# Graph attention in split single precision: the projection as seven products of half the size

**Trace summary.** The page is one execution under the profiler, slowest core; times in us unless marked ns, Lnnn a source line. Parts: engine busy times, 40 slices in busy tenths (PEclk is TensorE's granted clock), DMA queues, the critical chain, the costliest instruction groups (busy, mean ns, idle before and its releaser), DMA issues.

```text
span 153.1 us, 2169 instructions; the slowest of 8 cores (150.1 to 153.1 us)
## 1 busy us (share of the span) xinstructions
PE 146.4 (96%) x652; PEld 121.3 (79%) x652; DVE 98.2 (64%) x160; ACT 60.5 (40%) x100; POOL 19.1 (12%) x42
## 2 busy tenths in 40 slices
PE   6999999999999999999999999999999999999960
PEld 6988888888888887888888888888888888888840
DVE  0475779999156996967779779864246347428432
ACT  3155765896235371251632536931302210212001
POOL 2000000000000003030300300000031431440721
PEclk9998888999999999999999999888899999999999
DMA  4899980052000000440624408300002232321021
GB/s 130 171 282 273 280 238 2 2 178 96 4 0 0 0 0 0 135 146 0 173 101 133 141 4 215 59 0 2 0 0 74 101 105 75 131 71 68 36 101 68
DMA packets 6587, 13.77 MB, mean 90 GB/s; under 512 B 688, under 2 KB 1200, under 8 KB 6576
## 3 DMA queue, kind: packets, MB, share of 16 engines
q1 hardware_dynamic: 6432, 13.50, 29.6%
q10 hardware_dynamic: 144, 0.13, 0.3%
HBM read 11.53 MB, written 2.10 MB: 89 GB/s over the span
## 4 chain that ended last, share of the span: by engine, by line
PE 96%; DVE 1%; issue 0%; ACT 0%; POOL 0%; DVEq 0%; ACTq 0%; POOLq 0%
PE ps L283 28%; PE ps L284 28%; PE ps L285 28%; PE ps L300 3%; PE ps L334 2%; PE ps L310 2%; PE ps L307 2%; PE ps L348 1%; PE ps L353 1%; PE ps L341 1%; DVE stats L803 0%; DVE xt_raw L929 0%; ACT xt_raw L651 0%; POOL filler_bits L943 0%; PE ps L463 0%
## 5 line engine op out<-in xcount | busy, mean ns | idle before, releaser
L284 PE MATMUL ps<-b_lo,b_hi 128*128 128x512 f32 x64 | 25.5, 398 | 0.0
L283 PE MATMUL ps<-b_hi 128*128 128x512 f32 x64 | 25.5, 398 | 0.0
L285 PE MATMUL ps<-b_hi,b_lo 128*128 128x512 f32 x64 | 25.5, 398 | 0.0
L769 DVE TENSOR_TENSOR b_lo<-probs,b_hi 128x1024 fp32r<-128x1024 f32 x8 | 9.8, 1225 | 16.1 <-ACT b_hi L557 16.1
L557 ACT CAST b_hi<-probs 128x1024 fp32r<-128x1024 f32 x8 | 8.4, 1051 | 22.6 <-PE ps L285 22.6
L958 POOL TENSOR_TENSOR probs<-xt_raw,probs 128x512 f32<-128x512 f32 x4 | 5.2, 1302 | 78.9 <-ACT probs L530 78.9
L283 PEld LDWEIGHTS ps<-b_hi 128*128 128x128 f32 x64 | 12.4, 194 | 2.6
L285 PEld LDWEIGHTS ps<-b_hi,b_lo 128*128 128x128 f32 x64 | 12.4, 194 | 2.6
L284 PEld LDWEIGHTS ps<-b_lo,b_hi 128*128 128x128 f32 x64 | 12.4, 194 | 2.6
L284 PE MATMUL ps<-xt_lo,a_hi 128*128 128x512 f32 x32 | 13.0, 407 | 0.0
L285 PE MATMUL ps<-xt_hi,a_lo 128*128 128x512 f32 x32 | 13.0, 407 | 0.0
(11 more groups left out here) (97 smaller groups left out, 259.9 us busy)
## 6 DMA issues: line engine op xcount, KB each, us to landing
xt_raw<-adj_t SPq DMA_DIRECT2D x8, 512.0 KB, 3.4
xt_raw<-x_t SPq DMA_DIRECT2D x8, 256.0 KB, 10.6
xt_raw<-x SPq DMA_DIRECT2D x8, 256.0 KB, 2.8
out<-xt_raw SPq DMA_DIRECT2D x8, 256.0 KB, 2.1
probs<-wk_t SPq DMA_DIRECT2D x4, 256.0 KB, 5.9
probs<-w SPq DMA_DIRECT2D x1, 1024.0 KB, 12.6
probs<-wq_t SPq DMA_DIRECT2D x2, 256.0 KB, 7.2
probs<-wq_t SPq DMA_DIRECT2D x3, 128.0 KB, 5.9
```

The costliest lines, as they stand in the source:

```text
L283: pe.matmul(dst, left[0], right[0], start=first, stop=False, skip_group_check=onto)
L284: pe.matmul(dst, left[0], right[1], start=False, stop=False, skip_group_check=onto)
L285: return pe.matmul(dst, left[1], right[0], start=False, stop=last, skip_group_check=onto)
L769: nc.vector.tensor_tensor(p_lo[:, n % 2, :, :], probs[:, :, tile(n)], p_hi[:, n % 2, :, :].bitcast(F32), ALU.subtract).then_inc(p_split, 1)
```

**Timings so far.**

| | before |
|---|---|
| median of 3 runs | 152.96 us (152.93 to 153.16) |
| the profiled execution: its time / the span of the slowest core | 154.44 us / 153.1 us |
| busy: TensorE / VectorE / ScalarE / GpSimd | 96% / 64% / 40% / 12% |
| chain that ended last | TensorE 96%, VectorE 1%, the others 0% |
| TensorE instructions | 652, of them 50 of the warm-up |

**Reference program.**

```python
output = x @ weight
q, k   = x @ wq, x @ wk
alpha  = maximum(q @ k.T, 0) * (adj != 0)     # 1024 x 1024
alpha  = softmax(alpha, axis=0)               # over the rows of q, for each row of k
x      = layernorm(x + alpha @ output)
```

**Patch.** The projection itself is written as seven products of half the size (two output tiles, two blocks of the inner dimension, 512 columns), with sums of a's blocks as the one operand and the x^T blocks and sums s, which the groups use as well, as the other. T3 comes out of PSUM directly; T1, T2 and T4 are formed by three pairs of sums in place of four. Products are summed onto copies in PSUM: ScalarE copies P1 (`copy_p1`) and P6 is added to it by TensorE, so that `form_p1_p6`, `form_c21` and GpSimd's sum go. Three tiles of V stand ahead of the projection, two behind it, three behind the groups. w is loaded and split block by block between the blocks of x^T. Two of the four splits of the second half of x^T stand behind the sums of T2 on VectorE. The first rows of x are loaded in the second group and not behind the groups. The lower row block is masked in two halves.

```diff
-            for t in range(KT):
-                pe.wait_ge(a_split, t + 1)
-                pe.wait_ge(xt_split, t + 1)
-                for e in range(KT):
-                    mm = passes(q_ps[0][e], (a_hi[:, t, tile(e)], a_lo[:, t, tile(e)]),
-                                (xt_hi[:, t, half(0)], xt_lo[:, t, half(0)]), t == 0, t == KT - 1)
...
-            for m in range(EARLY - 1):
-                make_v(m)
-            for e in range(KT):
...
-                    mm = passes(q_ps[1][e], (a_hi[:, t, tile(e)], a_lo[:, t, tile(e)]),
-                                (xt_hi[:, t, half(1)], xt_lo[:, t, half(1)]), t == 0, t == KT - 1)
...
-            make_v(EARLY - 1)
+            for k in range(KT):
+                pe.wait_ge(xt_split, k + 1)
+                pe.wait_ge(w_split, k + 1)
+                for m in range(FRONT):
+                    mm = v_tile(m, k)
...
+            def q_product(dst, r, c, onto, done):
+                if c == 0:
+                    pe.wait_ge(a_split, a_split_count(r))
+                hi, lo = a_operand(r)
+                for k in range(KH):
+                    if c == 0 and r in (T1, T2, T3, R22):
+                        pe.wait_ge(s_split, {T1: 0, T2: 1, T3: 2, R22: 3}[r] * KH + k + 1)
+                    mm = passes(dst[c], (hi[:, k, tile(c)], lo[:, k, tile(c)]), x_block(r, k),
+                                k == 0 and not onto, k == KH - 1, onto)
+                mm.then_inc(done, 1)
+            q_product(q11_ps, R11, 0, False, q_p1_done)
+            pe.wait_ge(v_stored, 1)
+            q_product(q11_ps, R11, 1, False, q_p1_done)
+            for c in range(KH):
+                pe.wait_ge(q_p1_stored, c + 1)
+                q_product(q11_ps, R21, c, True, q11_done)
+            for c in range(KH):
+                pe.wait_ge(v_stored, c + 2)
+                q_product(q_t3_ps, T1, c, False, q_p5_done)
+            for c in range(KH):
+                pe.wait_ge(q_p5_added, c + 1)
+                q_product(q22_ps, T2, c, True, q_p6_done)
+            pe.wait_ge(xt_split, KT + KH)
+            for c in range(KH):
+                q_product(q_t3_ps, T4, c, True, q_t3_done)
+            for c in range(KH):
+                pe.wait_ge(q_p6_copied, c + 1)
+                q_product(q22_ps, T3, c, True, q22_done)
+            for c in range(KH):
+                q_product(q12_ps, R22, c, True, q12_done)
+            pe.wait_ge(b_split, b_lo_count(R11, 0))
+            pe.wait_ge(t_summed, t_count(T2, 0))
+            make_v(FRONT)
...
+            make_v(FRONT + 1)
...
-                pe.wait_ge(p1_stored, i + 1)
+                pe.wait_ge(p1_copied, i + 1)
+                block_product(sum3, T2, True, p6_done)
                 block_product(sum1, R21, True, c11_done)
-                pe.wait_ge(p1_p6_done, i + 1)
+                pe.wait_ge(e_stored, i + 1)
                 block_product(sum3, T3, True, p67_done)
```

VectorE's order from the last split of the weights to the groups:

```diff
             split_xt(0, 0)
+            split_w(0)
             split_xt(1, 0)
-            split_a(0)
+            split_w(1)
+            split_a(R11)
             split_xt(2, 0)
-            split_a(1)
+            split_w(2)
+            split_a(R21)
+            split_a(R22)
             split_xt(3, 0)
-            split_a(2)
-            split_a(3)
...
+            split_w(3)
+            sum_x(1)
+            sum_a(T1)
+            sum_a(T3)
+            sum_a(T2)
+            sum_a(T4)
+            split_a_sum(T1)
+            split_s(1, 0)
+            split_s(1, 1)
+            sum_x(2)
+            split_a_sum(T2)
+            split_s(2, 0)
+            add_q_p5(0)
+            split_s(2, 1)
+            add_q_p5(1)
+            split_a_sum(T4)
+            split_xt(2, 1)
+            split_xt(3, 1)
+            sum_x(3)
+            split_a_sum(T3)
+            split_s(3, 0)
+            split_s(3, 1)
+            sum_x(4)
+            split_s(4, 0)
+            split_s(4, 1)
             split_b(R11, 0)
+            form_t(T2, 0)
             split_b(R11, 1)
+            form_t(T2, 1)
+            split_xt(0, 1)
+            split_xt(1, 1)
+            form_t(T1, 0)
+            form_t(T1, 1)
+            split_b(T1, 0)
+            split_b(T1, 1)
+            split_b(R22, 0)
+            split_b(T3, 0)
...
```

More of the change, by code:

```diff
@@ L28, in graph_attention_layernorm @@
     PAIRS = MT // 2
-    EARLY = 4
+    FRONT = 3
+    EARLY = 5
     MIX = 4
@@ L87, in graph_attention_layernorm @@
         v_raw = sb("v_raw", [P, EARLY, D], F32)
-        p1 = [rows[:, i % 2, :] for i in range(PAIRS)]
         least = sb("least", [P, MT], F32)
@@ L104, in graph_attention_layernorm @@
         a_ps = [ps[:, t, :] for t in range(KT)]
[L105 to L108, removed]
+        q11_ps = [ps[:, bank, :] for bank in (7, 4)]
+        q_t3_ps = [ps[:, bank, :] for bank in (5, 6)]
+        q22_ps = [ps[:, bank, :] for bank in (0, 1)]
+        q12_ps = [ps[:, bank, :] for bank in (2, 3)]
+        v_ps = [ps[:, bank, :] for bank in (4, 5, 6, 7, 4, 7, 4, 5)]
+        group_ps = [[ps[:, bank, :] for bank in ((5, 6, 0), (1, 2, 3))[g % 2]] for g in range(PAIRS)]
+        mix_ps = [ps[:, (6, 0, 1, 2)[n % MIX], :] for n in range(MT)]
         warm_ready = sem("warm_ready")
@@ L114, in graph_attention_layernorm @@
         wk_loaded = [sem(f"wk_loaded{k}") for k in range(KT)]
-        w_loaded = sem("w_loaded")
+        w_loaded = [sem(f"w_loaded{k}") for k in range(KT)]
         xt_loaded = [sem(f"xt_loaded{i}") for i in range(KT * NH)]
@@ L129, in graph_attention_layernorm @@
         a_hi_done = sem("a_hi_done")
+        a12_stored = sem("a12_stored")
+        a_summed = sem("a_summed")
+        at_hi_done = sem("at_hi_done")
         a_split = sem("a_split")
-        q_done = sem("q_done")
-        q_stored = sem("q_stored")
+        q_p1_done = sem("q_p1_done")
+        q_p1_stored = sem("q_p1_stored")
+        q11_stored = sem("q11_stored")
+        q11_done = sem("q11_done")
+        q_p5_done = sem("q_p5_done")
+        q_p5_added = sem("q_p5_added")
+        q_p6_done = sem("q_p6_done")
+        q_p6_copied = sem("q_p6_copied")
+        q_t3_done = sem("q_t3_done")
+        q22_done = sem("q22_done")
+        q12_done = sem("q12_done")
         s_summed = sem("s_summed")
@@ new lines, in a_operand, with a_sum, a_block @@
+        def a_operand(r):
+            if r in (R11, R21, R22, T1):
+                at = (R11, R21, R22, T1).index(r)
+                pair = a_hi[:, at, :], a_lo[:, at, :]
+            else:
+                at = {T2: 7 + T2, T3: 7 + T4, T4: 7 + T3}[r]
+                pair = b_hi[:, at, :], b_lo[:, at, :]
+            return [part.rearrange("p (k e) -> p k e", k=KH) for part in pair]
+        def a_sum(r):
+            return blocks[:, 12 + r - T1, :].rearrange("p (k e) -> p k e", k=KH)
+        def a_block(i, j):
+            return ps[:, i * KH:(i + 1) * KH, (left, right)[j]]
@@ L214, in c_place, with a_split_count @@
+        a_split_order = [R11, R21, R22, T1, T2, T4, T3]
+        a_sum_order = [T1, T3, T2, T4]
+        def a_split_count(r):
+            return a_split_order.index(r) + 1
         def c_place(g, i, j):
             return probs[:, i * PAIRS + g, half(j)]
[L219 to L222, removed]
@@ L225, in t_count, with b_hi_count, b_lo_count @@
+        xt_order = [(k, 0) for k in range(KT)] + [(2, 1), (3, 1), (0, 1), (1, 1)]
         def t_count(r, c):
             return t_order.index((r, c)) + 1
+        def b_hi_count(r, c):
+            return b_hi_order.index((r, c)) + 1
+        def b_lo_count(r, c):
+            return b_lo_order.index((r, c)) + 1
         m_order = [m for i in range(PAIRS) for m in (i, PAIRS + i)]
@@ L243, in _ @@
                     sp.dma_start(wqk_raw[:, 2 * k, :], wq_t[tile(k), :]).then_inc(wq_loaded[k], DMA)
[L244 to L248, removed]
+            for k in range(KT):
+                sp.dma_start(xt_raw[:, k, half(0)], x_t[tile(k), half(0)]).then_inc(xt_loaded[k], DMA)
+                sp.dma_start(w_raw[:, k, :], w[tile(k), :]).then_inc(w_loaded[k], DMA)
+            for k in (0, 2, 1, 3):
+                sp.dma_start(xt_raw[:, k, half(1)], x_t[tile(k), half(1)]).then_inc(xt_loaded[KT + k], DMA)
             sp.wait_ge(xt_split, KT * NH)
@@ L258, in _ @@
                     sp.dma_start(graph[:, slot, :], adj_t[tile(slot * PAIRS + i), :]).then_inc(graph_loaded[slot], DMA)
-            sp.wait_ge(c21_done, PAIRS)
-            for n in range(XS):
-                sp.dma_start(rows[:, n, :], x[tile(n), :]).then_inc(rows_loaded[n], DMA)
+                if i == 1:
+                    for n in range(XS):
+                        sp.dma_start(rows[:, n, :], x[tile(n), :]).then_inc(rows_loaded[n], DMA)
             for n in range(MT):
@@ L285, in passes, with v_tile @@
                 return pe.matmul(dst, left[1], right[0], start=False, stop=last, skip_group_check=onto)
+            def v_tile(m, k):
+                return passes(v_ps[m], (xt_hi[:, k, tile(m)], xt_lo[:, k, tile(m)]),
```

(252 more changed lines are left out.)

112 lines of the change are left out of this document (37 added, 75 removed).

**Forecast.** The prediction took TensorE to bound the kernel: 152.96 us, less 2.7 us for twelve passes saved, plus 0.4 us for new waits, gives 150.6 us, with a range of 149.7 to 152.3 us.

**Effect.** New time over old: 0.9864, so faster.

The kernel takes 150.94 us (150.84 to 151.00, 4 runs) after the change and 153.05 us (152.93 to 153.16, 4 runs) before it: a ratio of 0.9864, with an interval of 0.9848 to 0.9879. That is 2.11 us less. The forecast was 150.6 us, from 149.7 to 152.3 us.

The account below looks back on a forecast made before the run.

Parts of the forecast that it names:

- TensorE alone sets the end: Whole kernel: TensorE's share of the chain of waits is 96%, so only passes taken away or pauses put in move the end.
- Twelve passes at 0.227 us: Projection: it falls from 96 passes to 84, V and the groups keep theirs, which saves 2.7 us.
- TensorE has no pause before: Kernel before, between warm-up and last row block: the list of waits names no pause of TensorE.
- the new waits: Projection and group 0: operands ready just as TensorE comes, least to spare at three places; some 0.4 us lost in all.
- The two late splits of x^T: Projection's T4: its two late splits on VectorE are among the operands with least to spare, within the 0.4 us.
- The sum onto T2: Projection's T2: its onto-sum is among the operands with least to spare, within the 0.4 us.
- the first group's T3: Group 0: T3 is among the operands with least to spare, within the 0.4 us.
- ScalarE's copies have a product of six passes to hide behind: Within the groups: the copies have six passes, 1.4 us, to hide behind, while VectorE loses two sums a group.
- three tiles of V just cover the tail to the first mixing product: Tail: 8.2 us of V against 8.5 us to the probabilities' first split, less about 0.6 us of masking; should just fit.
- The strongest way to slower: Projection: six hand-overs between chained products each 0.6 us late lose 3.6 us, giving 153.9 us; slower had chance 0.14.

**Why the prediction was right, and where one of its terms was off.**

The main cause is that TensorE does 12 passes less. It bounds the kernel before and after, a pass costs 0.227 us at a full clock, and 12 of them are 2.72 us; three new pauses give back 0.99 us of that. On the four cores whose clock ran alike in the two profiles, TensorE's time from its first pass on x^T to its last one fell by 1.82 us, and 2.72 - 0.99 = 1.73. With 12 passes put back behind the groups the new kernel took 2.6 us more, and was then 0.6 us slower than the kernel before, with as many passes. On cores whose clock was held lower, with a pass of 0.262 us, no pause was left, and the change gained 3.15 us, which is 12 x 0.262.

- That TensorE alone sets the end, and that only passes and pauses count: right. VectorE has the same busy time as before (98.0 us for 98.2), ScalarE has 4.6 us more and GpSimd 5.2 us less, and none of this shows in the span.
- Twelve passes at 0.227 us, 2.7 us: right.
- That TensorE has no pause before: nearly. In the first group it paused for 0.07 to 0.15 us, and at a full clock for 0.17 us where it enters the projection (seen in the kernel before with 12 passes left out, which is the same up to there).
- What the new waits take, some 0.4 us: mis-sized; the three pauses are 0.99 us. The two late splits of x^T that the projection's T4 waits for were named, and cost 0.29 us. The sum onto T2, named as well, cost 0.05 us, and the first group's T3 nothing to speak of.
- That within the groups ScalarE's copies have a product of six passes to hide behind: this step failed in the first group, and cost 0.53 us. The copy of P1 + P6 does hide, but T4's two high splits were queued behind it on ScalarE; VectorE then did T4's low splits, the mask and the sum of C22, in this order, and TensorE waited for the last. With one high split ahead of the copy this pause went, and the span fell by 0.55 us.
- That three tiles of V just cover the tail to the first mixing product: nearly; a pause of 0.17 us. The estimate counted to the end of VectorE's split and left out the 0.25 us from there to TensorE's first pass.
- The strongest way to slower, six hand-overs among the seven products, each 0.6 us late: did not come. Within the projection TensorE waited 0.29 us for the late splits and 0.05 us at T2; the pause of 0.53 us lies behind the projection, in the first group.

The time was forecast at 150.6 us, 2.36 us below the kernel before; it was 150.94, 2.11 below. The terms of the prediction as measured give 1.73 us, and the span of cores at a full clock fell by 2.05 us. Most of the 0.3 us between are the pauses that the kernel before had itself, 0.17 and 0.07 to 0.15 us, of which the new order has the first on few cores and the second on none; with them, and the 0.05 us at T2, the sum is 1.9 to 2.0 us, and about 0.1 us stays open. So the forecast came closer than its terms: it put the new pauses 0.6 us too low and those of before at nothing, and that the two errors have opposite signs was luck.

Moving both late splits into VectorE's idle time ahead of T1's split took the pause at the projection's T4 away and put another at T2: the idle time at a full clock was 0.2 to 0.7 us, one of them takes 0.60 us, T2 waited 0.5 to 1.1 us, and the span did not fall (147.5 us for 147.3). With one moved, and T4's high split ahead of the copy, the span fell by 0.8 us: most of what the pauses cost came from the order of ScalarE's and VectorE's work, and not from the seven products.

**What to carry to other kernels.**

Where one engine has no idle time, price a change by its instructions taken away, times the distance between two starts, and then look for each new wait at the last operation ahead of it, on the engine that delivers it, with the hand-over counted too. An operation whose inputs are ready (here T4's first high split) should not stand behind one that waits for TensorE's own progress. Idle time seen on one core is no room on all: the same gap on VectorE was 0.6 to 2.3 us over the cores of one execution, and 0.2 to 0.7 us on four cores of another whose TensorE ran at a full clock from the start.

**What the runs showed of the hardware.**

The hand-over from VectorE to TensorE took 0.25 us in all three pauses on the core shown, from the end of VectorE's operation to the start of the next pass, and the second distance behind a pause is longer by 0.08 us too: a pause costs 0.08 us more than its wait.

On one core a long pause was followed by a lower clock. In the kernel before with 12 passes left out, TensorE of that core stood for 2.1 us in its dense work, and a microsecond after it had started again its granted clock fell from 1.00 to 0.50, the 1.2 GHz level, for some 3 us; passes then started 0.43 us apart. Behind the pauses of 0.3 and 0.5 us of the kernel after the change the distances are 0.227 us again.

Cores were held at 0.82 for a whole execution while others of the same die ran at a full clock, the 2.4 GHz level. These are cores of one execution of the kernel with T4's split ahead of the copy; cores 0 to 3 are one die:

```profile
core 0: 146.8 us, clock 1.000
core 1: 146.7 us, clock 0.999
core 2: 165.9 us, clock 0.819
core 3: 166.1 us, clock 0.819
```

A stretch at a granted 0.81 lies between the two levels, and a pass there took 0.262 us, 15% more than 0.227 and not the 23% that 1 / 0.81 gives. The Trainium skill, page "TensorE: Matmul & The Clock Gate", section "Seeing it yourself", tells of a peak-current limit that sets a whole die to 13/16 of the clock, 0.8125: the traces agree with the level (0.81 in the held stretches), not with the whole die, as cores 0 and 1 above were not held.
